# A two-layer graph kernel: the pairs of the last gather groups get a segment of their own behind the attention loop

### Which function is being tuned?

```python
edge_index = jnp.stack([src, dst])
xn = _layernorm(x, axis=-1)
x = x + _L0_gnn_ref(xn, L0_gnn_W_self, L0_gnn_W_neigh, src, dst) + _L0_mix_ref(xn[None], ...)[0]
x = x + _L0_ffn_ref(_layernorm(x, axis=-1)[None], ...)[0]
xn = _layernorm(x, axis=-1)
x = x + _L1_gnn_ref(xn, edge_index, L1_gnn_W, L1_gnn_b) + _L1_mix_ref(xn[None], ...)[0]
x = x + _L1_ffn_ref(_layernorm(x, axis=-1)[None], ...)[0]

def _L0_gnn_ref(feat, W_self, W_neigh, src, dst):      # the part around the change
    ...
    msg = h_sparse[src]
    summed = jax.ops.segment_sum(msg, dst, num_segments=n)
    deg = jax.ops.segment_sum(jnp.ones((src.shape[0],), dtype=feat.dtype), dst, num_segments=n)
    neigh = summed / jnp.maximum(deg, 1.0)[:, None]
    return h_self + neigh
```

### What does the change do?

The list of segment starts gets one more entry. The 35th segment ends with group 34, and groups 35 to 48 form a 36th segment, which VectorE and TensorE run after the loop over the chunks, in both layers.

```diff
-        seg_row = sb("seg_row", [1, NC * PARTS + 1], I32)
+        seg_row = sb("seg_row", [1, NC * PARTS + 2], I32)
...
                 parts = NC * PARTS
-                ch.link(v.tensor_copy(seg_row[:, 1:parts], bi_row[:, 0:parts - 1]))
-                ch.link(v.tensor_copy(seg_row[:, parts:parts + 1], bi_row[:, NG - 1:NG]))
+                ch.link(v.tensor_copy(seg_row[:, 1:parts + 1], bi_row[:, 0:parts]))
+                ch.link(v.tensor_copy(seg_row[:, parts + 1:parts + 2], bi_row[:, NG - 1:NG]))
...
                 ch.end(NC)
+                segment(L, NC * PARTS, n0, 0, 1)
 
                 nl = v.value_load(bi_row[0:1, NG - 1:NG], min_val=NG, max_val=MAXN - 2)
...
                     if L == 0:
                         segment(L, c * parts + at0, n0, 5, 7)
+                segment(L, NC * PARTS, n0, 0, 1)
                 nE = (E0, E1)[L]
```

### What did one profiled run look like?

One profiled execution on the slowest core, in us unless ns is written; L12 is line 12 of the kernel. 1 busy time (PEld: TensorE's weight loads), 2 busy tenths in 40 slices (PEclk: granted clock), 3 DMA queues, 4 the chain that ended last, 5 costly groups with the idle time before them and its releaser, 6 DMA issues.

```text
span 1742.0 us, 24562 instructions
## 1 busy us (share of the span) xinstructions
PE 1329.4 (76%) x5630; PEld 1031.1 (59%) x5631; DVE 875.9 (50%) x2998; ACT 388.4 (22%) x634; POOL 915.0 (53%) x954
## 2 busy tenths in 40 slices
PE   4778788887789957068277887877899781599996
PEld 3656566676667737067145655665677581366674
DVE  7974565555655566348522335666555442031314
ACT  3422223121220013057132210000000140233321
POOL 3127777777777710526677777777777003201111
PEclk8989989999989985579688888998999885799998
DMA  8614344343343310189454444444333004333410
GB/s 307 241 56 118 106 118 118 103 119 104 104 135 105 104 29 1 71 256 321 132 187 120 120 133 118 120 118 118 103 105 105 4 1 168 112 113 101 131 67 23
DMA packets 102916, 205.29 MB, mean 118 GB/s; under 512 B 20930, under 2 KB 64379, under 8 KB 101832
## 3 DMA queue, kind: packets, MB, share of 16 engines
q0 software_dynamic: 46048, 118.34, 22.8%
q1 hardware_dynamic: 56808, 86.27, 14.7%
HBM read 164.28 MB, written 50.09 MB: 123 GB/s over the span
## 4 chain that ended last, share of the span: by engine, by line
PE 35%; DVE 6%; issue 3%; DVEq 2%; ACT 2%; DMA 1%; POOL 1%; SPq 1%; POOLq 0%; ACTq 0%
PE ps L1513 12%; PE ps L1709 6%; PE ps L1698 6%; DVE TE L1147 2%; PE ps L1495 2%; PE ps L1402 2%; PE ps L1625 2%; PE ps L1610 1%; PE ps L1396 1%; POOL slots L548 1%; DVE oh L975 1%; SPq L394 1%; DMA acc<-both 1%; PE ps L1523 1%; DVE X L1192 1%
## 5 line engine op out<-in xcount | busy, mean ns | idle before, releaser
L1513 PE MATMUL ps<-ring,oh 128*128 x2336 | 589.4, 410 | 124.6 <-DVE oh L975 117.8
L1513 PEld LDWEIGHTS ps<-ring,oh 128*128 128x128 f32 x2336 | 468.9, 205 | 241.5 <-issue 169.2
L526 POOL DMA_INDIRECT ring<-table,src x392 | 378.7, 966 | 118.5 <-issue 117.0
L526 POOL DMA_INDIRECT ring<-both,src x392 | 376.3, 960 | 121.9 <-issue 121.3
L975 DVE TENSOR_SCALAR oh<-iota,dst 128x128 f32 x1168 | 260.8, 308 | 324.2 <-PE ps L1513 233.3
L548 POOL DMA_INDIRECT slots<-X,sidx x50 | 50.2, 1003 | 213.7 <-DVEq L1290 110.0
L567 POOL DMA_INDIRECT out_dram<-Wk,oidx x32 | 31.4, 982 | 209.7 <-DVEq L1350 188.2
L1709 PE MATMUL ps<-ring,acc 128*128 128x256 f32 (+1 forms) x512 | 112.6, 381 | 0.8 <-ACT acc L828 0.8
L1698 PE MATMUL ps<-xT,ring 128*128 128x489 f32 x256 | 108.7, 584 | 1.1 <-issue 1.1
L1709 PEld LDWEIGHTS ps<-ring,acc 128*128 128x128 f32 (+1 forms) x512 | 94.4, 186 | 17.3 <-ACT acc L828 1.5
L1332 DVE TENSOR_TENSOR Wk<-ps,lng 128x768 f32<-128x768 f32 x7 | 6.7, 958 | 192.4 <-PE ps L1709 192.4
(11 more groups left out here) (323 smaller groups left out, 1764.7 us busy)
## 6 DMA issues: line engine op xcount, KB each, us to landing
ring<-w_dram SPq DMA_DIRECT2D x16, 1024.0 KB, 6.7
slots<-acc SPq DMA_DIRECT2D x4, 1820.0 KB, 7.6
xT<-xnT_d SPq DMA_DIRECT2D x10, 640.0 KB, 4.5
ring<-table,src POOLq DMA_INDIRECT x392
ring<-both,src POOLq DMA_INDIRECT x392
ring<-ew_dram SPq DMA_DIRECT2D x32, 192.5 KB, 4.0
ring<-slots SPq DMA_DIRECT2D x10, 520.0 KB, 6.3
acc<-ew_dram SPq DMA_DIRECT2D x24, 192.5 KB, 4.2
```

Source lines behind the costliest of these rows:

```text
L526: gp.indirect_dma_start(ring4[:, g % R, j, 0:D], None, table[L], bass.IndirectOffsetOnAxis(ap=src[:, t:t + 1], axis=0)).then_inc(slot_in[g ...
L1513: i = mm(ps[:, bass.ds(((n + n0) % 2) * B + 6 * B, AP_)], oh[:, j, :], ring[:, bass.ds((g % R) * (GT * AP_) + j * AP_, AP_)], start=j == 0 ...
```

### How long did it take before?

| What | Number |
|---|---|
| Time, median of 3 runs | 1743.48 us (1743.19 to 1750.77) |
| Profiled execution: time / span | 1743.75 us / 1742.0 us |
| TensorE / VectorE / GpSimd busy, share of the span | 76% / 50% / 53% |
| Indirect gathers, layer 0: busy, count, mean of one | 378.7 us, 392, 966 ns |
| TensorE busy and granted clock, 520 to 545 us | 23.31 us of 25.00, 0.86 |
| TensorE busy and granted clock, 595 to 621 us | 25.87 us of 26.00, 1.00 |
| TensorE busy and granted clock, 1306 to 1331 us | 24.80 us of 25.00, 1.00 |

### What was predicted before the run?

TensorE's back-to-back pairs were taken to bound the last segments, so moved closing work stops them. Layer losses of 3 and 2.5 us (5.5 less 3 back) made some 5 us: 1748.5 us, range 1743 to 1754.

### What happened to the run time?

About level: a run takes 0.44% more time than it did.

| | before | after |
|---|---|---|
| Time, median of 7 runs | 1743.48 us (1743.18 to 1750.77) | 1752.5 us (1749.93 to 1755.46) |
| Ratio, 95% interval | | 1.0044 [1.0025, 1.0063] |
| Profiled execution: time / span | 1743.75 / 1742.0 us | 1749.93 / 1748.2 us |

The kernel became slower by 0.44%, 7.7 us of 1743.48 by the ratio, between 4.4 and 11.0 us by its interval. The two profiled executions differ by 6.2 us, and that is what the traces can account for: the profiled one of the kernel after is the fastest of its seven.

What follows compares the result with a forecast made beforehand.

Steps and rivals of the forecast that it cites:

- The segment does not wait for the gather: Long last segment, both layers: TensorE runs pairs back to back, 3.74 us each; only 1.77 us idle, in the first layer.
- Layer 0 loses about 3 us: First layer: pairs end near 642 instead of 630.78, last add under 1 us behind, about 3 us later than 639.62.
- Layer 1 loses 5.5 us up to its last add: Second layer: pairs end near 1375.5, last add near 1376.5 instead of 1370.92, 5.5 us later.
- A warm TensorE gives 3 us back: Second layer, aggregate's products: TensorE arrives warm, so the first 20 matmuls take 4.56 us instead of 7.63, 3 us back.
- The low clock lasts for two pairs behind each gap: After the gap, two pairs take 9.97 us instead of 7.48, 2.5 us more; near 1756 us if several pairs.

### Why was the prediction right?

It forecast 1748.5 us, within 1743 to 1754, some 5 us of loss and no change by half a per cent; 1752.5 us were measured, 1.0044 times the time before, with an interval of [1.0025, 1.0063], so a loss just under the bound, which the interval reaches past. The main cause is the one it gave: in the last segment of each layer the pairs (a group of gathered rows with one window of nodes) run back to back on TensorE, so the closing work of the fifth chunk (the end of its layer norm in layer 0, the last third of the inverse in layer 1), moved among them, stops them, for 10.8 us in layer 0 and 13.1 us in layer 1, while the last add comes only 8.3 and 8.5 us closer to the last pair. The closing work by itself nearly cancels: where TensorE waits behind it, it took 6.75 us in layer 0 and 10.1 in layer 1 at its new place, 6.6 and 8.4 at its old one, and 1.7 us of the difference in layer 1 are its own 20 matmuls at the low clock. The loss is what it costs to start the pairs again: the new loop's entry and first one-hots (4.1 and 3.0 us, where 2.3 and 0.7 us passed before the last add), the low clock behind the gap, and in layer 1 a slower pace.

- *The segment does not wait for the gather.* Held. Before the change TensorE waited 1.77 us for gathered rows at the end of layer 0's segment, and in layer 1 it finished 11.7 us after the last gather was issued (1350.18 to 1361.85). The run that settles it left out a quarter of each pair's one-hots and matmuls, in both kernels, so that the pairs waited for the gather, 3.6 to 3.9 us before the last group alone: there the same change made the kernel 21.4 us faster, 1723.16 instead of 1744.54 us.
- *Layer 0 loses about 3 us.* Held, and by its terms: 10.5 us of gap, 2.5 at the low clock and the absorbed 1.77 were forecast. It lost 2.7, from the segment's first matmul to the last add: a gap of 10.8 us, 2.3 us for two pairs at the low clock, less 1.77 us of absorbed waiting, less 8.3 us since the last add comes 0.6 us behind the pairs instead of 8.8. These make 3.0, 0.3 more than was measured; the difference is not attributed.
- *Layer 1 loses 5.5 us up to its last add.* Too small: it lost 8.5. The gap is 13.1 us, two cold pairs add 1.4, and the new loop runs at 3.84 us a pair against 3.755 before (158 matmuls in 37.08 us), with short waits some 2.4 us over the 24 pairs behind the cold ones (92.9 us against 90.5); 8.5 us come off at the end. The prediction had 10.5 us for the gap, 2.5 for the cold pairs and nothing for the pace, and its end of the pairs, 1375.5, is 0.6 us later than these terms make. The sizes of the gap and of the pace were wrong here, not the mechanism. With only the last group moved behind the loop, so that two pairs run in it, layer 1 lost 5.9 us.
- *A warm TensorE gives 3 us back.* Too small as well: the delay against the kernel before falls from 11.4 us at layer 1's last add to 6.2 at the end of the profile. The aggregate's first product gives 3.05 us (4.58 against 7.63), the second 1.1 (6.54 against 7.63), and the rest comes before the fourth is added. The two errors, 3.0 us too little loss and 2.2 too little return, nearly cancel, and that is luck.
- *The gather is not held up so far that it matters.* The prediction did not speak of it, and it is the strongest rival. In layer 1 of the changed kernel the gather did stop once for 5.43 us, since the ring was full. But behind it TensorE's only waits, 2.0 us in all, are for its own issue and for one-hots, none for gathered rows; and with only the last group moved, the gather was held for 1.4 us in layer 1, which still lost 5.9 us.
- *The low clock lasts for two pairs behind each gap.* Held: a granted clock of 0.64 between 520 and 545 us against 0.86 before, and 9.80 and 8.90 us for two pairs after the gaps, 2.3 and 1.4 more than at full clock, where 2.5 each was forecast. With matmuls of no use in the gaps two pairs took 7.52 and 7.70 us, and the last add then came 0.6 us later than before instead of 2.7 in layer 0, 4.7 instead of 8.5 in layer 1, where 1.7 of the 3.8 us lie ahead of the inserted matmuls. So in the traces the clock is most of layer 0's loss. Yet the median of that kernel, 1749.13 us, was 1.0044 times the kernel before, the same ratio as the changed kernel's, with runs that spread over 12 us, so what the clock is worth in time is not shown. The Trainium skill, "TensorE: Matmul & The Clock Gate", Part 1, says that the throttled clock is the default state and that activity releases it; the traces agree, since pairs behind a gap of 10.8 us ran cold (9.80 us) and those behind inserted work did not (7.52).

Of the new loop's entry the profiles show only that VectorE was idle for 2.85 us in layer 0 and 1.66 us in layer 1 between the end of the closing work and the loop's first one-hot, put down to issue. What the entry is made of stays open, and a loop without pairs behind the old order was not tried.

### What carries over to other kernels?

Moving work forward, into a stream that comes before it, gains only if the stream waits for something while that work runs, so read first what ends the idle time of the engine that paces it: here TensorE had 25.87 busy us of 26.00, and the work only changed its place. Count also what it costs to start the stream again behind the moved work, because that is what is lost: here the work itself took nearly as long in both places (6.75 and 6.6 us in layer 0), and the loop's entry, the first one-hots and two pairs at the low clock came on top. And when two limits end within a few us of each other, as the gather and the pairs do here, relieving one alone may show nothing: a quarter less TensorE work ended the pairs only some 2 us sooner and gave no gain until the closing work was moved too, and both together gave 18.5 us (1723.16 against 1741.65).

### What did the runs show of the hardware that was not expected?

- A loop of the same source text ran its pairs at two paces: 3.755 us in layer 1's old segment, 3.84 in the loop behind it, with VectorE idle 1.08 us and 1.29 us before a pair's first one-hot. In layer 0 the loop behind ran at 3.72 (127 matmuls in 29.52 us). Why is open.
- TensorE's state after a short gap differs from run to run: the 20 matmuls of the closing work took 6.24 us in the changed kernel and 4.56 in the one with inserted matmuls, behind idle times of 2.26 and 2.30 us and ahead of anything that differs between the two in that layer. With only the last group moved they took 6.24 us behind 2.22. The Trainium skill, "TensorE: Matmul & The Clock Gate", Part 1, says that the number of matmuls that run cold varies between runs of one kernel; these rows fit that, though each is one run of a kernel of its own.
- With lighter pairs TensorE itself slowed: its granted clock was 0.82 between 545 and 621 us, against 1.00 before, with idle times of 2.6 to 5.6 us for the gather between the groups, and the last 24 matmuls took 7.16 us where 12 at full clock took 2.87.
